# Split-off count blocks in two fp16 products with one addition each, in a graph network kernel with its blocks in DRAM

## The chip, the cores and the metric

The kernel runs on one core of a Trainium2 chip. The metric is the device time of one execution in microseconds (us). Engine names: PE is TensorE, DVE is VectorE, ACT is ScalarE, POOL is GpSimd, SP is SyncE.

## What is computed

Eight layers over 3125 nodes with 256 features and 53125 directed edges. The change touches two of them, which sum rows of neighbours over the edges (`_segment_sum`), once in the first and four times in the second. The reference, cut:

```python
def _L2_gnn_ref(x, edge_index, W, b):
    h = jnp.einsum('nd,od->no', x, W) + b
    row, col = (edge_index[0], edge_index[1])
    return jax.ops.segment_sum(h[col], row, num_segments=h.shape[0])

def _hconv(x, W, b, src, dst, n):      # twice in _L3_gnn_ref
    xt = x @ W
    ...
    m = jax.ops.segment_sum(xt[src], dst, num_segments=n) * Binv[:, None]
    out = jax.ops.segment_sum(m[dst], src, num_segments=n) * Dinv[:, None]
    return out + b
...
x = x + _L2_gnn_ref(_layernorm(x, axis=-1), edge_index, L2_gnn_W, L2_gnn_b)
x = x + _L3_gnn_ref(_layernorm(x, axis=-1), edge_index, L3_gnn_W1, L3_gnn_b1, L3_gnn_W2, L3_gnn_b2, L3_gnn_a)
```

## The kernel before

The nodes lie in 25 tiles of 128 (`NT`). The edges are counted once into 25 x 25 cells of 128x128 fp16 counts, so that a sum over neighbours is a product of cells with the feature rows, 25 products for each target tile. 27 more blocks of 128x128 counts (`SPILL`) hold what was split off from full cells; which source tile and which target tile each belongs to is known only at run time, from a table of int32 in SBUF (`T.spill`, two rows of 32 places, the first 27 in use). Other tables are read in the same way: `starti` in five groups of five values, `bt_dst` in groups of ten. Cells and split-off blocks are staged in DRAM (`cells`: `by_src_cells`, `by_dst_cells`).

The feature rows are kept as two fp16 halves in `parts` (or `means`), one tile beside the other: the high half at column `X_HIGH`, then a column of ones that counts the edges, then at `X_LOW` the rest, scaled up by 2048 (`LOW_UP`). A tile ends at `X_END`.

`dense_aggregate` (line 1522) makes one such sum over all 25 target tiles. It runs five times in the program, in this order: at 3442 us with a tail that transposes the cells as well (`flipped`), at 4190 us, at 4373 us, at 4590 us and at 4773 us. The first, third and fifth have a `Tail`, which normalizes finished tiles and starts the next layer; the first and fifth count no edges. Each aggregate has two stages:

- The split-off stage (lines 1584 to 1591 on PE, 1652 to 1655 on DVE). `spill`, all 27 blocks, is loaded by one DMA; DVE clears `acc` meanwhile (line 1640). Then, in three groups of nine (`FIVE` = 9), `loaded` (line 1007) puts nine tile numbers into registers, on PE the sources, on DVE the targets; each group is one TENSOR_LOAD instruction on each engine. For each block PE makes two products with the same block as weights, the high half into `po[..., 0, :]` and the low half into `po[..., 1, :]`, and DVE adds both into `acc` in two instructions (`add`, line 1645): first low/2048 (line 1647), then high (line 1650).
- The main stage: for each target tile PE makes 25 products with the high halves and 25 with the low ones, DVE adds the two sums, and `finish` and the tail follow.

PE and DVE run ahead of one another by the `OUT` buffers of `po`: 2 in the first aggregate, 4 in the second and fourth, 3 in the third and fifth. `summed` counts what PE has finished, `kept` what DVE has taken. Each engine runs its own instructions in program order. In the fifth aggregate `hyper_finish` gives POOL one long instruction, `y<-y,bias` (line 529), that starts as soon as its bias is loaded.

Of the kernel before, what the change touches and what calls it, by code (L numbers as in the profile page):

```python
# [9 lines left out]
F16 = mybir.dt.float16  # L10
ALU = mybir.AluOpType
ACT = mybir.ActivationFunctionType
AX = mybir.AxisListType

P = 128
N = 3125
D = 256
NT = -(-N // P)
# [13 lines left out]
HEADS = 4  # L32
HD = D // HEADS
TW = D + HEADS
X_HIGH, X_LOW, X_END = 0, D + 2, 2 * D + 2
LOW_UP = 2048.0
TOP_EXP = 14
PADKEY = NP_
# [26 lines left out]
def ds(a, n):  # L65
    return bass.ds(a, n)
# [558 lines left out]
def norm_product(k, ctx, weights, bias, width, y=False, yT=False, out=None, table=None, attention=None,  # L625
# [90 lines left out]
    def scalar(act):  # L716
        act.wait_ge(var, 1)
        act.activation(rstd[:], rstd[:], ACT.Sqrt).then_inc(root, 1)
        act.sem_inc(taken, 2)
        if scalar_keeps:  # L720
            act.sem_inc(kept, banks)

        def take(t, h):
            act.wait_ge(turned, t + 3)
            act.wait_ge(prod, (t + 1) * nblk)
            if yT:
                act.activation(k.yT[:, :, ds(t * P, P)], pst[:, h, 0:KC, :], ACT.Copy)
            act.activation(yt[h][:], pst[:, h, 0:KC, :], ACT.Copy).then_inc(taken, 1)  # L728

        def lower(t, h):  # L730
            act.wait_ge(kept, t + 1 + banks)
            act.activation(parts[:, ds(t, 1), X_LOW:X_END], rest[h][:], ACT.Copy, scale=LOW_UP).then_inc(lowered, 1)
        if parts is not None:
            act.sem_inc(lowered, 2)
            take(0, 0)
            take(1, 1)
            lower(0, 0)
            with act.Fori(0, (NT - 3) // 2) as i:
                for q in (1, 2):
                    take(i * 2 + q + 1, (q + 1) % 2)  # L740
                    lower(i * 2 + q, q % 2)
            take(NT - 1, 0)
            lower(NT - 2, 1)
            lower(NT - 1, 0)
            return
        if not scalar_keeps:
            by_parity(act, take)
            return

        def keep(i, h):  # L750
            t = i * 2 + h
            wait(act, stored[h], i * 16)
            for j in range(nblk):
                act.wait_ge(prod, t * nblk + j + 1 + ahead)
                act.activation(row[h][:, j * bw:(j + 1) * bw],
                               acc[:, h if nblk == 1 else j, 0:bw], ACT.Copy).then_inc(kept, 1)

        def pair(i):
            for h in range(2):
                take(i * 2 + h + 1, 1 - h)  # L760
                keep(i, h)
        act.wait_ge(filled, 1)
        take(0, 0)
        pair(0)
        with act.Fori(0, (NT // 2 - 2) // 2) as i:
            for q in (1, 2):
                pair(i * 2 + q)
        pair(NT // 2 - 1)
        keep(NT // 2, 0)
# [25 lines left out]
    def vector(dve):  # L795
        if yT:
            dve.memset(k.yT[:, :, NP_:], 0.0)
        if parts is not None:
            dve.memset(parts[:, :, D:X_LOW], 1.0)
        statistics(dve)  # L800

        def normalize(t, h):
# [56 lines left out]
class Tail:  # L859
# [29 lines left out]
    def start(self, dve):  # L889
        if self.yT:  # L890
            dve.memset(self.k.yT[:, :, NP_:], 0.0)
        if self.parts is not None:
            dve.memset(self.parts[:, :, D:X_LOW], 1.0)
        if self.hyper is not None:
            dve.wait_ge(self.hyper.loaded, 32)

# [81 lines left out]
    def lower(self, act, t):  # L978
        if self.parts is not None:
            act.wait_ge(self.kept, t + 1)  # L980
            act.activation(self.parts[:, t:t + 1, X_LOW:X_END], self.rest[t % 2][:], ACT.Copy,
                           scale=LOW_UP).then_inc(self.lowered, 1)


# [537 lines left out]
def dense_aggregate(k, ctx, cells, side, T, parts, acc, finish, flipped=None, tail=None, counted=True):  # L1522
# [7 lines left out]
    wide = 512 if counted else D  # L1530
    ones = 1 if counted else 0
    block = [sb(f"block{i}", [P, NT, P], F16) for i in range(DEEP)]
    spill = sb("spilled", [P, SPILL, P], F16)
    po = ps("po", [P, OUT, 2, wide])
    got = [k.dma_sem(f"dense_got{i}") for i in range(DEEP)]
    sgot = k.dma_sem("dense_spilled")
    summed, kept = k.sem("dense_summed"), k.sem("dense_kept")
    into, of = side, 1 - side
    FIVE = 9
    if flipped is not None:  # L1540
        idh = sb("idh", [P, P], F16)
        turned = [sb(f"turned{i}", [P, SPILL, P], F16) for i in range(2)]
# [26 lines left out]
    def tensor(pe):  # L1569
# [11 lines left out]
        if flipped is not None:  # L1581
            pe.wait_ge(named, 1)
            flip_blocks(0, spill, SPILL)
        for s in range(0, SPILL, FIVE):
            at = loaded(k, mybir.EngineType.PE, T.spill[0:1, of, s:s + FIVE], 0, NT - 1)
            for j in range(FIVE):
                n = s + j
                pe.wait_ge(kept, n + 1)
                for v in range(2):
                    mm = product(po[:, n % OUT, :, :], v, spill[:, n, :], at[j], True, True)  # L1590
                mm.then_inc(summed, 1)
        for t in range(NT):
            n = SPILL + t
            pe.wait_ge(got[t % DEEP], 16 * (t // DEEP + 1))
# [44 lines left out]
    def vector(dve):  # L1639
        dve.memset(acc[:], 0.0)  # L1640
        dve.sem_inc(kept, OUT)
        if tail is not None:
            tail.start(dve)
        dve.drain()
        def add(n, into):
            dve.wait_ge(summed, n + 1)
            dve.scalar_tensor_tensor(out=into[:, :, 0:D], in0=po[:, n % OUT, 1:2, 0:D], scalar=1.0 / LOW_UP,  # L1647
                                     in1=into[:, :, 0:D], op0=ALU.mult, op1=ALU.add)
            dve.drain()
            dve.tensor_tensor(into[:, :, 0:D + ones], into[:, :, 0:D + ones], po[:, n % OUT, 0:1, 0:D + ones], ALU.add)  # L1650
            dve.drain().then_inc(kept, 1)  # L1651
        for s in range(0, SPILL, FIVE):
            at = loaded(k, mybir.EngineType.DVE, T.spill[0:1, into, s:s + FIVE], 0, NT - 1)
            for j in range(FIVE):
                add(s + j, acc[:, ds(at[j], 1), :])
        for t in range(NT):
            if tail is not None and t >= 3:
                tail.keep(dve, t - 3)
            add(SPILL + t, acc[:, t:t + 1, :])
            finish(dve, t, acc[:, t:t + 1, :])  # L1660
            if tail is not None:
                tail.normalize(dve, t)
        if tail is not None:
            for t in range(NT - 3, NT):
                tail.keep(dve, t)
# [10 lines left out]
def means_finish(k, ctx, parts):  # L1676
# [5 lines left out]
    def finish(dve, t, sums):  # L1682
        h = t % 2
        if t == 0:
            dve.memset(parts[:, :, D:X_LOW], 1.0)
        high, rate = parts[:, t:t + 1, X_HIGH:D], count[h][:, :, 0]
        dve.tensor_scalar(count[h][:], sums[:, :, D:D + 1], 1.0, None, ALU.max)
        dve.drain()
        dve.reciprocal(count[h][:], count[h][:])
        dve.drain()  # L1690
        dve.tensor_scalar(high, sums[:, :, 0:D], rate, None, ALU.mult)
        dve.drain()
        dve.scalar_tensor_tensor(out=rest[h][:], in0=sums[:, :, 0:D], scalar=rate, in1=high,
                                 op0=ALU.mult, op1=ALU.subtract)
        dve.drain()
        dve.tensor_scalar(parts[:, t:t + 1, X_LOW:X_END], rest[h][:], LOW_UP, None, ALU.mult)
    return finish


# [1046 lines left out]
```

## Time and profile before

| | us |
|---|---|
| Median of 3 runs | 5206.7 |
| Lowest and highest of the 3 | 5205.6, 5207.05 |
| The profiled execution | 5211.98 |
| Its span in the trace | 5210.2 |
| PE busy in the span | 3677.4 |
| DVE busy in the span | 2397.3 |
| Mean granted TensorE clock (1 is full speed) | 0.778 |

The span is the time from the first to the last record of the profiled execution. It is one execution, 5.3 us above the median of the runs. Busy times are sums over the whole program, whose stages are bound by different engines; so what a change is worth is read in its own stage.

### The profile page before, as it was taken

The numbers are of one execution on the slowest core, as the hardware profiler recorded it, in microseconds if no ns is written. First come the engines' busy times: TensorE is split into PE (matmuls) and PEld (weight loads), VectorE is DVE, ScalarE is ACT, GpSimd is POOL, SyncE is SP. The second block draws the span as 40 slices with busy tenths as digits, with TensorE's granted clock in tenths as the row PEclk, the third lists the DMA queues.
The fourth block names the chain that finished last, engine by engine and source line by source line (L and its number), as shares of the span: only waits on it lengthen the run. The fifth ranks groups of instructions, "written<-read, shape, count | busy, mean of one in ns | idle before, by whom it ended". The sixth has DMA issues, their size and how long they took to land. (4 is left out here: it accounts for less than half of the span.)

```text
span 5210.2 us, 79730 instructions
## 1 busy us (share of the span) xinstructions
PE 3677.4 (71%) x22693; PEld 2854.2 (55%) x22694; DVE 2397.3 (46%) x7724; ACT 1353.4 (26%) x3470; POOL 1731.4 (33%) x1822
## 2 busy tenths in 40 slices
PE   5410066665299999444566668879899877977988
PEld 2310044442188875233445556659788756856877
DVE  6930155556521120799545541244322354554672
ACT  0000245551022223355333323225322200100122
POOL 4777676661677740000677720000000000001010
PEclk6555577776579999555777768869899988988999
DMA  2000133331100013111555520027200023323310
GB/s 98 21 3 3 50 100 97 97 98 32 36 4 3 3 37 148 58 61 60 134 148 148 147 42 13 2 76 223 65 0 0 2 96 106 127 93 106 128 42 25
DMA packets 307157, 356.07 MB, mean 68 GB/s; under 512 B 224241, under 2 KB 255303, under 8 KB 305409
## 3 DMA queue, kind: packets, MB, share of 16 engines
q1 hardware_dynamic: 237312, 233.68, 14.2%
q0 software_dynamic: 69632, 119.86, 9.3%
q8 instruction: 96, 1.57, 0.1%
q14 instruction: 117, 0.95, 0.1%
HBM read 273.77 MB, written 100.96 MB: 72 GB/s over the span
## 5 line engine op out<-in xcount | busy, mean ns | idle before, releaser
L1027 POOL DMA_INDIRECT rows<-table,meta_src x440 | 416.7, 947 | 731.0 <-PEq L1096 597.2
L415 POOL DMA_INDIRECT slots_src<-meta_dst,row_src x440 | 432.7, 983 | 260.8 <-issue 133.7
L2187 PEld LDWEIGHTS ph<-yT,w 128*128 128x128 f32 x4048 | 488.0, 193 | 42.0 <-issue 32.8
L2187 PE MATMUL ph<-yT,w 128*128 (+1 forms) x4048 | 503.3, 278 | 8.1 <-ACTq L2218 4.4
L1027 POOL DMA_INDIRECT rows<-table,meta_dst x440 | 416.7, 947 | 192.4 <-issue 100.0
L2234 ACT ACTIVATE h<-ph,b 128x128 f32<-128x128 f32 x1000 | 285.9, 368 | 704.2 <-PE pm L2192 610.6
L415 POOL DMA_INDIRECT slots_dst<-pay,row_dst x416 | 401.5, 965 | 186.7 <-issue 126.4
L2265 DVE TENSOR_TENSOR hm<-h,pm 128x512 f32<-128x512 f32 x200 | 137.5, 687 | 632.5 <-ACT h L2234 632.5
L1090 PE MATMUL pacc<-rows,oh 128*128 128x256 f32 x880 | 300.9, 495 | 174.9 <-DMA rows<-table,meta_src 158.2
L1572 PE MATMUL po<-parts,block 128*128 128x256 f16 (+1 forms) x3750 | 417.7, 273 | 1.1 <-DVEq L1651 1.1
L2207 PE MATMUL po<-w,hm 128*128 128x256 f32 x1600 | 398.8, 392 | 0.8 <-DVE hm L2265 0.8
L1797 PE MATMUL pacc<-rows,oh 128*128 128x260 f32 x880 | 313.8, 504 | 115.7 <-DVE acc L1930 66.1
L1572 PEld LDWEIGHTS po<-parts,block 128*128 128x128 f16 x3750 | 363.4, 97 | 49.9 <-issue 1.8
L1090 PEld LDWEIGHTS pacc<-rows,oh 128*128 128x128 f32 x880 | 203.2, 247 | 228.4 <-issue 173.0
L701 PE MATMUL acc<-w,yt 128*128 128x448 f32 (+3 forms) x900 | 314.3, 492 | 4.2 <-ACT yt L728 3.3
L2207 PEld LDWEIGHTS po<-w,hm 128*128 128x128 f32 x1600 | 287.5, 189 | 52.7 <-DVE hm L2265 1.0
L1159 DVE TENSOR_TENSOR acc<-acc,pacc 128x256 f32 x440 | 185.2, 421 | 272.6 <-PE pacc L1090 226.5
L1797 PEld LDWEIGHTS pacc<-rows,oh 128*128 128x128 f32 x880 | 194.3, 242 | 191.9 <-DVE acc L1930 98.7
L1478 PE MATMUL pcells<-shot,dhot 128*128 128x128 bf16 x1072 | 160.6, 285 | 187.4 <-DVE shot L1463 86.8
L934 POOL COPY y<-tail_tile 128x256 f32<-128x256 f32 x50 | 20.1, 402 | 800.1 <-DVE tail_tile L923 800.1
L1572 PE MATMUL po<-means,block 128*128 128x256 f16 (+1 forms) x2500 | 285.0, 274 | 1.1 <-DVEq L1651 1.1
L1647 DVE SCALAR_TENSOR_TENSOR acc<-po,acc 128x256 f32 (+1 forms) x260 | 110.4, 425 | 356.3 <-PE po L1572 309.5
(430 smaller groups left out, 5996.8 us busy)
## 6 DMA issues: line engine op xcount, KB each, us to landing
block<-cells_src SPq DMA_DIRECT2D x75, 800.0 KB, 4.4
block<-cells_dst SPq DMA_DIRECT2D x50, 800.0 KB, 4.3
table<-row SPq DMA_DIRECT2D x25, 896.0 KB, 3.6
segments<-stage SPq DMA_DIRECT2D x163, 128.0 KB, 1.7
cells_src<-segments SPq DMA_DIRECT2D x652, 32.0 KB
cells_dst<-turned SPq DMA_DIRECT2D x25, 800.0 KB, 5.4
w<-in_f_w SPq DMA_DIRECT2D x4, 2048.0 KB, 9.6
rows<-table,meta_dst POOLq DMA_INDIRECT x440, 2.8
```

The costliest lines, as they stand in the source:

```text
L415: pool.indirect_dma_start(out=S.slots, out_offset=bass.IndirectOffsetOnAxis(ap=S.row[:, c:c + 1], axis=0), in_=pay[:, c, :], in_offset=Non ...
L701: mm = pe.matmul(into, yt[h][:, c, :], w[:, c, part], start=(c == 0), stop=(c == KC - 1 and bias is None))
L1027: pool.indirect_dma_start(out=rows[:, slot, :], out_offset=None, in_=table, in_offset=bass.IndirectOffsetOnAxis(ap=idx[:, n, field:field + ...
L1090: pe.matmul(pacc[:, n % 4, 0:D], oh[h][:, j, :], rows[:, n, :], start=True, stop=True).then_inc(rdone, 1)
L1159: dve.tensor_tensor(acc[:, ds(bs[j], 1), 0:D], acc[:, ds(bs[j], 1), 0:D], pacc[:, n % 4:n % 4 + 1, 0:D], ALU.add).then_inc(added, 1)
L1478: pe.matmul(pc[:, ds(at[j], 1), :], dhot[:, n % RING, :], shot[:, n % RING, :], start=False, stop=True, skip_group_check=True).then_inc(do ...
L1572: return pe.matmul(out[:, n, 0:w], lhs, parts[:, ds(t, 1), a:a + w], start=first, stop=last)
L1797: pe.matmul(pacc[:, n % 4, 0:TW], oh[h][:, j, :], rows[:, n, :], start=True, stop=True).then_inc(rdone, 1)
L2187: mm = pe.matmul(ph[g % 2][:, j, :], w1[:, c, n * P:(n + 1) * P], k.yT[:, c, ds(t * P, P)], start=(c == 0), stop=(c == KC - 1))
L2207: mm = pe.matmul(po[:, q, 0:D], hm[g % 2][:, j, :], w2[:, g * G + j, :], start=(g == 0 and j == 0), stop=False)
L2234: mm = act.activation(h[g % 2][:, j, :], ph[g % 2][:, j, :], func, bias=b1[:, g * G + j:g * G + j + 1])
L2265: dve.tensor_tensor(hm[g % 2][:], h[g % 2][:], pm[g % 2][:], ALU.mult).then_inc(gated, 1)
```

## The change

The split-off stage now makes one sum in PSUM from both halves. DVE first makes a copy of the 27 blocks divided by 2048, `spill_low`. For each block PE multiplies that copy with the low half (times 2048), starting a sum in PSUM, and the block itself with the high half, ending it. DVE adds that sum into `acc` in one instruction (`add_high`, line 1650 of the changed kernel) instead of two. PE starts when the copy is ready (`halved`); its wait stands ahead of its first register load. The tile numbers come in four groups of 7, 7, 7 and 6 (`FEW`). The low half has two more columns, of zeros, so that its product has the width of the high one with its column of ones: a tile of `parts` is now 516 instead of 514 fp16 wide. The main stage is as before.

```diff
-X_HIGH, X_LOW, X_END = 0, D + 2, 2 * D + 2
+X_HIGH, X_LOW, X_END = 0, D + 2, 2 * D + 4
...
             dve.memset(parts[:, :, D:X_LOW], 1.0)
+            dve.memset(parts[:, :, X_LOW + D:X_END], 0.0)
...
-    spill = sb("spilled", [P, SPILL, P], F16)
+    spill, spill_low = sb("spilled", [P, SPILL, P], F16), sb("spilled_low", [P, SPILL, P], F16)
...
-    FIVE = 9
+    FEW = 7
...
-        for s in range(0, SPILL, FIVE):
-            at = loaded(k, mybir.EngineType.PE, T.spill[0:1, of, s:s + FIVE], 0, NT - 1)
-            for j in range(FIVE):
+        pe.wait_ge(halved, 1)
+        for s in range(0, SPILL, FEW):
+            at = loaded(k, mybir.EngineType.PE, T.spill[0:1, of, s:min(s + FEW, SPILL)], 0, NT - 1)
+            for j in range(len(at)):
                 n = s + j
                 pe.wait_ge(kept, n + 1)
-                for v in range(2):
-                    mm = product(po[:, n % OUT, :, :], v, spill[:, n, :], at[j], True, True)
-                mm.then_inc(summed, 1)
+                pe.matmul(po[:, n % OUT, 0, 0:D + ones], spill_low[:, n, :], parts[:, ds(at[j], 1), X_LOW:X_LOW + D + ones],
+                          start=True, stop=False)
+                pe.matmul(po[:, n % OUT, 0, 0:D + ones], spill[:, n, :], parts[:, ds(at[j], 1), X_HIGH:D + ones],
+                          start=False, stop=True).then_inc(summed, 1)
...
+        def add_high(n, into):
+            dve.tensor_tensor(into[:, :, 0:D + ones], into[:, :, 0:D + ones], po[:, n % OUT, 0:1, 0:D + ones], ALU.add)
+            dve.drain().then_inc(kept, 1)
+
...
-            dve.tensor_tensor(into[:, :, 0:D + ones], into[:, :, 0:D + ones], po[:, n % OUT, 0:1, 0:D + ones], ALU.add)
-            dve.drain().then_inc(kept, 1)
-        for s in range(0, SPILL, FIVE):
-            at = loaded(k, mybir.EngineType.DVE, T.spill[0:1, into, s:s + FIVE], 0, NT - 1)
-            for j in range(FIVE):
-                add(s + j, acc[:, ds(at[j], 1), :])
+            add_high(n, into)
+        dve.wait_ge(sgot, 16)
+        dve.tensor_scalar(spill_low[:], spill[:], 1.0 / LOW_UP, None, ALU.mult)
+        dve.drain().then_inc(halved, 1)
+        for s in range(0, SPILL, FEW):
+            at = loaded(k, mybir.EngineType.DVE, T.spill[0:1, into, s:min(s + FEW, SPILL)], 0, NT - 1)
+            for j in range(len(at)):
+                dve.wait_ge(summed, s + j + 1)
+                add_high(s + j, acc[:, ds(at[j], 1), :])
```

How it moves instructions, at the start of the fifth aggregate. On DVE before, from the clearing of `acc` on (`yT` is a part of the tail; each ISA row works out the address of a tile from a register, and its wait is for PE's sum):

```order
L1640 MEMSET acc 128x6500
L891 MEMSET yT 128x2x128
L1009 TENSOR_LOAD spill
L1647 ISA [waits dense_summed_292]
L1647 SCALAR_TENSOR_TENSOR acc<-po,acc 128x256
L1650 TENSOR_TENSOR acc<-acc,po 128x256
```

On DVE now, the same place:

```order
L1644 MEMSET acc 128x6500
L892 MEMSET yT 128x2x128
L1660 TENSOR_SCALAR spilled_low<-spilled 128x3456 [waits dense_spilled_295]
L1011 TENSOR_LOAD spill
L1650 ISA [waits dense_summed_296]
L1650 TENSOR_TENSOR acc<-acc,po 128x256
```

The scaled copy stands between the clearing and the first register load, with a wait for the DMA of `spilled`; of the two instructions for a block one is left. Where a group of tile numbers ends, seven blocks on, DVE now has:

```order
L1650 ISA [waits dense_summed_296]
L1650 TENSOR_TENSOR acc<-acc,po 128x256
L1011 TENSOR_LOAD spill
L1650 ISA [waits dense_summed_296]
L1650 TENSOR_TENSOR acc<-acc,po 128x256
```

The next register load stands between two additions, as it stood before, after seven blocks instead of nine.

On PE before, the first instructions of the fifth aggregate:

```order
L1009 TENSOR_LOAD spill [waits dense_spilled_291]
L1572 ISA [waits dense_kept_293]
L1572 MATMUL po<-means,spilled 128x256
L1572 ISA
L1572 MATMUL po<-means,spilled 128x256
```

On PE now, the same place:

```order
L1011 TENSOR_LOAD spill [waits dense_halved_298,dense_spilled_295]
L1592 ISA [waits dense_kept_297]
L1592 MATMUL po<-means,spilled_low 128x256
L1594 ISA
L1594 MATMUL po<-means,spilled 128x256
```

The first register load, and with it every product behind it, now waits for the scaled copy (`dense_halved`) besides the DMA; the order of the halves is turned round, the count of products is the same.

## Rows read from the trace of the kernel before

**Rows 1.** Page, costliest groups: line, engine, operation, tiles, count, busy us, mean ns, idle

```profile
L1572 PE MATMUL po<-parts,block 128*128 128x256 f16 (+1 forms) x3750 | 417.7, 273 | 1.1 <-DVEq L1651 1.1
L1647 DVE SCALAR_TENSOR_TENSOR acc<-po,acc 128x256 f32 (+1 forms) x260 | 110.4, 425 | 356.3 <-PE po L1572 309.5
```

**Rows 2.** Busy time by stretch: PE, PEld, DVE, ACT, POOL, PEclk, DMA share, GB/s

```profile
3449.95:3483.39 33.44, 14.72 (x52) 5.26 (x50) 21.34 (x51) 0.64 (x2) 0.00 (x0) 0.50 0.15 52
4198.31:4230.41 32.10, 13.44 (x46) 4.87 (x47) 20.37 (x48) 0.00 (x0) 0.00 (x0) 0.50 0.05 20
4381.10:4414.04 32.94, 14.11 (x48) 5.05 (x49) 21.23 (x50) 0.00 (x0) 0.00 (x0) 0.50 0.12 49
4598.27:4630.06 31.79, 13.48 (x46) 4.83 (x46) 20.38 (x48) 0.00 (x0) 0.00 (x0) 0.50 0.05 22
4780.63:4813.75 33.12, 14.01 (x48) 5.10 (x49) 21.14 (x50) 0.00 (x0) 7.93 (x1) 0.50 0.09 37
```

**Rows 3.** Timeline, second aggregate, split-off stage: start, us, engine, operation

```profile
4199.96 0.42 DVE L1650 TENSOR_TENSOR acc<-acc,po 128x257 f32 x1
4200.55 0.61 PE L1572 MATMUL po<-parts,spilled 128*128 x2 [0.55 <-DVEq L1651]
4200.61 0.42 DVE L1647 SCALAR_TENSOR_TENSOR acc<-po,acc 128x256 f32 x1 [0.23 <-issue]
```

**Rows 4.** Timeline, second aggregate, DVE at the end of a group of nine

```profile
4208.01 0.42 DVE L1650 TENSOR_TENSOR acc<-acc,po 128x257 f32 x1
4210.76 0.42 DVE L1647 SCALAR_TENSOR_TENSOR acc<-po,acc 128x256 f32 x1 [2.33 <-issue]
```

**Rows 5.** Register loads by line, durations in ns min/median/max

```profile
L1009 DVEq TENSOR_LOAD <-spill x1: 861/861/861, 4197.3 to 4197.3; - x1
L1009 DVEq TENSOR_LOAD <-spill x1: 2067/2067/2067, 4208.5 to 4208.5; - x1
L1009 DVEq TENSOR_LOAD <-starti x5: 604/1180/1185, 1335.0 to 1342.0; - x5
L1002 DVEq TENSOR_LOAD <-bt_dst x44: 1069/1810/2320, 646.6 to 1238.8; - x44
```

**Rows 6.** Timeline, second aggregate, from the clearing of acc to the first addition

```profile
4191.74 5.47 DVE L1640 MEMSET acc<- 128x6500 f32 x1 [3.51 <-issue]
4195.89 1.89 PE L1572 MATMUL po<-parts,spilled 128*128 x8 [8.74 <-issue]
4198.31 0.42 DVE L1647 SCALAR_TENSOR_TENSOR acc<-po,acc 128x256 f32 x1 [1.09 <-PE po L1572]
```

**Rows 7.** Timeline, end of the split-off stage: second aggregate, then the first

```profile
4230.41 1.64 PEld L1572 LDWEIGHTS po<-parts,block 128*128 128x128 f16 x9 [0.90 <-issue]
3483.39 2.65 PEld L1578 LDWEIGHTS pturn<-idh,block 128*128 128x128 f16 x25
```

**Rows 8.** Groups by shape, DVE TENSOR_SCALAR: busy us, mean ns of one

```profile
L307 DVE TENSOR_SCALAR masks<-bucket 128x416 bf16<-128x416 bf16 x26 | 4.7, 258 | 0.1
L1687 DVE TENSOR_SCALAR count<-acc 128x1 f32<-128x1 f32 x50 | 7.6, 152 | 5.8
```

**Rows 9.** Timeline: POOL beside DVE, in the last aggregate, the last network, the start

```profile
4774.88 13.69 POOL L529 TENSOR_TENSOR y<-y,bias 128x6400 f32<-128x6400 f32 x1 [590.84 <-DMA slope<-in_g_a]
4991.14 13.75 POOL L2245 TENSOR_TENSOR x<-x,y 128x6400 f32<-128x6400 f32 x1 [10.92 <-SPq L156]
5000.19 4.85 DVE L2614 SCALAR_TENSOR_TENSOR own<-wall,wt,lower 128x128 bf16<-128x128 f32 x1
5.14 1.78 POOL L227 MEMSET meta_dst<- 128x472 f32 x2 [0.15 <-POOLq L224]
5.08 2.07 DVE L366 TENSOR_SCALAR tile<-raw 128x416 int32<-128x416 int32 x1 [3.77 <-DMA raw<-in_edges]
```

**Rows 10.** Busy time by stretch (columns as in rows 2), second aggregate, first tile

```profile
4230.41:4233.40 2.99, 2.96 (x14) 2.09 (x15) 2.24 (x6) 0.00 (x0) 0.00 (x0) 0.50 0.03 5
4233.40:4237.54 4.14, 4.14 (x39) 3.67 (x38) 0.31 (x1) 0.00 (x0) 0.00 (x0) 1.00 0.00 0
```

More of the change, by code:

```diff
@@ L731, in lower @@
             act.wait_ge(kept, t + 1 + banks)
-            act.activation(parts[:, ds(t, 1), X_LOW:X_END], rest[h][:], ACT.Copy, scale=LOW_UP).then_inc(lowered, 1)
+            act.activation(parts[:, ds(t, 1), X_LOW:X_LOW + D], rest[h][:], ACT.Copy, scale=LOW_UP).then_inc(lowered, 1)
         if parts is not None:
@@ L893, in start @@
             dve.memset(self.parts[:, :, D:X_LOW], 1.0)
+            dve.memset(self.parts[:, :, X_LOW + D:X_END], 0.0)
         if self.hyper is not None:
@@ L980, in lower @@
             act.wait_ge(self.kept, t + 1)
-            act.activation(self.parts[:, t:t + 1, X_LOW:X_END], self.rest[t % 2][:], ACT.Copy,
+            act.activation(self.parts[:, t:t + 1, X_LOW:X_LOW + D], self.rest[t % 2][:], ACT.Copy,
                            scale=LOW_UP).then_inc(self.lowered, 1)
@@ L1536, in dense_aggregate @@
     sgot = k.dma_sem("dense_spilled")
-    summed, kept = k.sem("dense_summed"), k.sem("dense_kept")
+    summed, kept, halved = k.sem("dense_summed"), k.sem("dense_kept"), k.sem("dense_halved")
     into, of = side, 1 - side
-    FIVE = 9
+    FEW = 7
     if flipped is not None:
@@ L1685, in finish @@
             dve.memset(parts[:, :, D:X_LOW], 1.0)
+            dve.memset(parts[:, :, X_LOW + D:X_END], 0.0)
         high, rate = parts[:, t:t + 1, X_HIGH:D], count[h][:, :, 0]
@@ L1695, in finish @@
         dve.drain()
-        dve.tensor_scalar(parts[:, t:t + 1, X_LOW:X_END], rest[h][:], LOW_UP, None, ALU.mult)
+        dve.tensor_scalar(parts[:, t:t + 1, X_LOW:X_LOW + D], rest[h][:], LOW_UP, None, ALU.mult)
     return finish
```

## The prediction

> **What bounds the kernel now.** I read the page first, for what the split-off blocks share with the rest. The product at line 1572 is among the costliest groups, but nearly all of it is the main stage; the addition at line 1647 has 260 instructions and 309.5 us of idle time ahead of it that PE's sums end [rows 1]. So in the main stage DVE waits for PE, and an addition saved there would bring nothing. The split-off stage must be read by itself.
>
> The stretches from the first addition of each aggregate to the moment at which PE gets its buffer for the main stage are 33.44, 32.10, 32.94, 31.79 and 33.12 us long, 163.4 us together, with PE busy for less than half and a granted clock of 0.50, its lower level, 1.2 GHz [rows 2]. The timeline says who sets the pace. DVE's addition at line 1650 starts 0.65 us before the next block's at 1647, and PE's two products start 0.17 us after 1650 has ended, because they wait for the buffer it frees [rows 3]. A block costs DVE 0.50 + 0.65 = 1.15 us: 0.42 in each instruction, 0.08 between them, 0.23 between blocks for the drain, the wait and the address. PE is behind it and waits. Where a group of nine tile numbers ends, DVE's next addition starts 2.75 us after the last one instead of 0.65 [rows 4]: 2.10 more, which is the register load, 2.07 [rows 5]. The main stage begins right after: in the second aggregate its first weight load starts at 4230.41, once the 24th block of 27 is added and frees the first of the four buffers, in the first aggregate 25 transposes start after the last split-off pair [rows 7]. So the time of this stage lies whole on the path.
>
> **The change, part by part.**
>
> *One addition fewer.* A block then costs DVE 0.42 + 0.23 = 0.65 us instead of 1.15. PE has to keep up. Two products take 0.61 us until the second is done [rows 3]; from the end of an addition I count 0.17 to PE's start, 0.61, and 0.1 to DVE's start, 0.88 us. With two buffers DVE does another block meanwhile, 0.23 + 0.42 + 0.23 = 0.88 us: just even. With three or four buffers there is room. I take 0.65 for all, and 0.70 as the upper bound for the first aggregate, which adds 1.2 us.
>
> *Four groups instead of three.* Loads of nine numbers take 0.86 us for the group at byte 0 of the table's row, 2.07 for those at bytes 36 and 72. `starti` (five values, every 20 bytes) takes 0.60 or 1.18, `bt_dst` (ten, every 40 bytes) 1.07 or 2.32 [rows 5]. I read it so: a group that starts at a multiple of 16 bytes is read four values at a time, any other one by one at 0.23 us each. The new groups start at bytes 0, 28, 56 and 84, so the last three are read one by one: 1.62, 1.62 and 1.40 us. With 0.03 beside each, DVE loses 4.73 us between blocks; before it lost 2 x 2.10 = 4.20. The other reading, that the first load of a stage is quick for its place, gives the same here.
>
> So the stretch becomes, for four buffers (24 blocks), 23 x 0.65 + 0.42 + 4.73 + 0.17 = 20.3 us, and for three (25 blocks) 20.9 us. In the first aggregate the last pair is released after 25 additions too and the transposes start 0.25 later: 21.2 us. Gains: 33.44 - 21.2 = 12.2; 32.10 - 20.3 = 11.8; 32.94 - 20.9 = 12.0; 31.79 - 20.3 = 11.5; 33.12 - 20.9 = 12.2. **Together 59.7 us.**
>
> *The scaled copy and the later start.* Now DVE clears `acc` until 4197.21 and adds 1.10 us later [rows 6], since PE has begun to fill its buffers beside the clearing. After the change nothing is filled. The copy has 3456 fp16 elements a partition. The nearest row of its kind, 16 bits in and out from SBUF, takes 258 ns for 416 elements; one of one element takes 152 [rows 8]. Their difference, 0.255 ns an element, gives 0.15 + 0.88 = 1.03 us, which I take; the upper bound is the clearing's pace, 5.47 us for 6500 elements, 2.9 us. Then in a row: 0.08 to start, 1.03, 0.15 to signal, PE's load of seven numbers from byte 0 (four reads, 1.07 as the ten of `bt_dst`), 0.12 to the first product, 0.61 + 0.1 to DVE: 3.2 us after the clearing, so 2.1 us more in each aggregate. DVE's own load is hidden behind PE's. **Cost 10.5 us.** The DMA of the blocks is no part of it: PE has multiplied by them from 4195.89 on, ahead of the clearing's end [rows 6].
>
> *The fifth aggregate.* There POOL runs `y<-y,bias` from 4774.88 for 13.69 us, until 4788.57; the clearing ends beside it. Two rows show what DVE does when POOL holds something it needs. A line 2614 instruction with two inputs in SBUF took 4.85 us, where the others of its line take 0.35, and ended 0.15 us after POOL's line 2245 had; a TENSOR_SCALAR with one input in SBUF (line 366) took 2.07 for 416 elements and ended 0.23 us after two POOL memsets [rows 9]. The scaled copy is a TENSOR_SCALAR from SBUF to SBUF. I take it to be held until 4788.57 and to end at about 4789.5 instead of 4780.7: **8.8 us more**. The additions today aren't held, since one input of each is in PSUM.
>
> The Trainium skill says the same as a rule: "SBUF — State Buffer", section "Who interferes with whom", has DVE and GpSimd share a port pair, locked for a whole instruction, and names tensor_scalar among the operations of DVE that take it in their fast modes. It speaks against this edit in this one place; the rows above agree. Without the lock the sum would be 8.8 us better.
>
> *The rest.* The zeros, 25 x 2 elements a partition, stand before the stages or in `finish`, beside PE's products. PE makes as many products as before; 257 columns instead of 256 change nothing that the waits show.
>
> **Sum:** 59.7 - 10.5 - 8.8 = 40.4 us. The profiled execution (5211.98) would be 5171.6; the median of the runs, 5206.7, which is 0.1% lower, becomes **5166.3 us**.
>
> **The clock** can move this. In the second aggregate it stayed at its lower level for 2.99 us of the main stage, in which 14 products ran where 4.14 us at the upper one took 39 [rows 10]. So the low start costs 1.5 us an aggregate. A denser stage of products could raise the clock before the main stage begins, or the shift could lengthen the low start by as much.
>
> **The rivals.**
>
> *The lock doesn't hold* (the copy runs beside POOL): 5166.3 - 8.8 = 5157.5 us. For it: line 366 stood beside memsets, not beside an addition. Against it: both rows of DVE that overlap long POOL work were held.
>
> *The clock rises in the split-off stage*: PE's two products fill 0.61 of 0.65 us instead of 1.15. Five times 1.5 us: 5159 us. Against it: the loads leave PE idle for 1.6 us every seven blocks.
>
> *The round trip sets the pace*: if DVE gets each sum only when PE has seen the buffer freed, a block takes 0.88 us and not 0.65: 5 x 24 x 0.23 = 28 us, 5194 us. Against it: this needs one buffer's worth of overlap less than the counts give.
>
> *Slower: the main products.* Their moving rows now lie 1032 bytes apart instead of 1028, and there are 6250 of them (3750 in [rows 1], 2500 more from `means`), all on the path. They start about 0.106 us apart at the upper clock (39 in 4.14 us) [rows 10]. This decides from 40.4 / 6250 = 6.5 ns each, or 6%; at 10% (11 ns) it costs 69 us: 5235 us. Nothing in the trace shows a pace that hangs on that distance; I can't exclude it.
>
> *It doesn't do what it says*: the order of instructions shows one addition a block, so no.
>
> **How the numbers follow.** The forecast, held copy and unchanged clock start, gets 0.64; the copy that isn't held 0.11; the clock 0.14; the round trip 0.06; slower products 0.03; something dearer that leaves it within 0.2%, 0.02. About 0.2% is what a measurement of this kernel can tell from no change, 10.4 us. The range goes down to 5153 for the copy not held with a little help of the clock, and up to 5181: the dearer copy, 4 x 1.9 = 7.5 us, the two buffers 1.2, clock starts longer by 1.2 each, 6. Faster 0.95, same 0.02, slower 0.03.
>
> **What would show it.** Right: in the split-off stages additions 0.65 us apart; gaps of 1.6 us in them, after 7, 14 and 21 blocks; the stretches of [rows 2] near 20 to 21 us; the copy near 1.0 us in four aggregates and near 10 us in the fifth, where it ends just after POOL. Wrong: additions 0.88 us or more apart; a copy of 1 us beside POOL; a granted clock above 0.50 in those stretches; main tiles longer than before.

## The result, and the profile after

The changed kernel takes 5170.57 us (median of 4 runs, 5170.02 to 5176.25), the kernel before beside it 5206.88: a ratio of 0.9932, 95% interval 0.9920 to 0.9944, 36.3 us less. The prediction was 5166.3 us, in a range of 5153 to 5181.

The profiled execution took 5170.02 us, with a span of 5168.2. From it, the five split-off stages, as in [rows 2]: busy time by stretch from each first addition to the first weight load behind the stage (PE, PEld, DVE, ACT, POOL, granted clock, DMA share, GB/s).

```profile
3445.11:3467.16 22.05, 14.23 (x51) 5.32 (x50) 10.65 (x26) 0.00 (x0) 0.00 (x0) 0.52 0.20 69
4184.60:4205.30 20.70, 12.16 (x52) 5.78 (x51) 10.18 (x24) 0.00 (x0) 0.00 (x0) 0.58 0.00 0
4360.05:4380.99 20.94, 14.16 (x52) 5.57 (x50) 10.61 (x25) 0.00 (x0) 0.00 (x0) 0.50 0.06 26
4567.77:4588.41 20.64, 13.09 (x52) 6.09 (x51) 10.18 (x24) 0.00 (x0) 0.00 (x0) 0.50 0.00 1
4751.39:4772.25 20.86, 14.05 (x52) 5.56 (x50) 10.53 (x25) 0.00 (x0) 0.00 (x0) 0.50 0.00 0
```

They last 105.2 us together, 58.2 less than the 163.4 of [rows 2]; the sum had 103.6. DVE has half of its instructions left, PE all of its products. The granted clock is still 0.50 in three of the stages. In the second it stood at 1.00 for 3.4 us in between. In the first it did so for the first 0.74 us only, the end of a rise that began ahead of the stage.

The timeline of the second aggregate shows the pace of DVE, the answer to [rows 3], and the end of a group, the answer to [rows 4]:

```profile
4192.53 0.42 DVE L1650 TENSOR_TENSOR acc<-acc,po 128x257 f32 x1 [0.23 <-PE po L1594]
...
4193.13 0.40 PE L1592 MATMUL po<-parts,spilled_low 128*128 x1
4193.18 0.42 DVE L1650 TENSOR_TENSOR acc<-acc,po 128x257 f32 x1 [0.23 <-PE po L1594]
...
4195.13 0.42 DVE L1650 TENSOR_TENSOR acc<-acc,po 128x257 f32 x1 [0.23 <-issue]
...
4197.43 0.42 DVE L1650 TENSOR_TENSOR acc<-acc,po 128x257 f32 x1 [1.88 <-PE po L1594]
```

Additions are 0.65 us apart (4192.53 to 4193.18) where a block took 1.15. At the end of a group the next one starts 2.30 us after the last, 1.65 more than the pace. In the first aggregate, with two buffers, the same view:

```profile
3446.40 0.42 DVE L1650 TENSOR_TENSOR acc<-acc,po 128x256 f32 x1 [0.23 <-PE po L1594]
...
3447.11 0.42 DVE L1650 TENSOR_TENSOR acc<-acc,po 128x256 f32 x1 [0.28 <-PE po L1594]
```

Here the distance is 0.71 us, and the next 0.65: DVE waits 0.23 and 0.28 us for PE by turns.

The register loads by line, as in [rows 5] (min, median, max in ns):

```profile
L1011 PEldq TENSOR_LOAD <-spill x20: 1065/1582/1711, 3443.3 to 4766.5; - x20
L1011 DVEq TENSOR_LOAD <-spill x20: 1030/1512/1639, 3443.3 to 4768.2; - x20
```

The shortest, 1.03 us, are those of the first groups. The others take 1.4 to 1.7.

The start of the second aggregate in the timeline, as in [rows 6]:

```profile
4175.80 5.47 DVE L1644 MEMSET acc<- 128x6500 f32 x1 [3.51 <-issue]
4181.36 1.06 DVE L1660 TENSOR_SCALAR spilled_low<-spilled 128x3456 f16<-128x3456 f16 x1
...
4183.84 0.39 PE L1592 MATMUL po<-parts,spilled_low 128*128 x1 [12.63 <-issue]
...
4184.60 0.42 DVE L1650 TENSOR_TENSOR acc<-acc,po 128x257 f32 x1 [2.18 <-PE po L1594]
```

From the end of the clearing (4175.80 + 5.47) to the first addition 3.33 us pass where it was 1.10. The copy takes its 1.06 us, PE stands until its registers are loaded, and the DMA of the blocks ends no wait.

The group of the copy (count, durations in ns as above), and the timeline of the fifth aggregate with POOL beside it:

```profile
L1660 DVE TENSOR_SCALAR spilled_low<-spilled x5: 1060/1060/9834, 3442.2 to 4739.4; 128x3456 f16<-128x3456 f16 x5
```

```profile
4734.64 13.67 POOL L529 TENSOR_TENSOR y<-y,bias 128x6400 f32<-128x6400 f32 x1 [566.54 <-DMA slope<-in_g_a]
...
4739.39 9.83 DVE L1660 TENSOR_SCALAR spilled_low<-spilled 128x3456 f16<-128x3456 f16 x1
4750.63 0.10 PEld L1592 LDWEIGHTS po<-means,spilled_low 128*128 128x128 f16 x1 [22.96 <-issue]
...
4751.39 0.42 DVE L1650 TENSOR_TENSOR acc<-acc,po 128x256 f32 x1 [2.16 <-PE po L1594]
```

In four aggregates the copy takes 1.06 us, the smallest and the median. In the fifth it takes 9.83 and ends at 4749.22, 0.91 us behind POOL's addition (4734.64 + 13.67 = 4748.31). The Trainium skill, "SBUF — State Buffer", section "Who interferes with whom", has a shared port pair locked for the whole instruction; this pair of rows agrees, with 9.83 against 1.06 us.

Where the time went, part by part, from the marks in the two timelines (us; "to the addition" counts from the end of the clearing, "low clock" is the time for which the granted clock stays at 0.50 after a main stage has begun; the fifth main stage runs to the end of the program):

| aggregate | to the addition, before / after | split-off stage | main stage to the next clearing | low clock |
|---|---|---|---|---|
| 1 | 1.35 / 3.30 | 33.44 / 22.05 | 708.35 / 708.64 | 2.48 / 2.58 |
| 2 | 1.10 / 3.33 | 32.10 / 20.70 | 144.04 / 145.84 | 2.99 / 5.14 |
| 3 | 1.18 / 3.44 | 32.94 / 20.94 | 177.67 / 177.98 | 3.68 / 3.52 |
| 4 | 1.08 / 3.32 | 31.79 / 20.64 | 143.74 / 145.15 | 2.69 / 4.32 |
| 5 | 1.35 / 12.35 | 33.12 / 20.86 | 396.37 / 395.91 | 3.33 / 1.38 |
| sum of the changes | +19.7 | -58.2 | +3.3 | |

The sum is -35.2 us, against -36.3 between the medians. The two profiled executions differ by 6.8 us more, all of it ahead of the first aggregate, where the two kernels differ only in the distance of the rows and the zeros; the start of that aggregate lay anywhere from 3435.9 to 3443.2 us in the traces of all kernels here, so I count nothing of it. The main stages gave back 3.3 us, half of it in the second. There the granted clock, the answer to [rows 10], stayed down for longer:

```profile
4205.30:4210.44 5.14, 5.11 (x25) 3.59 (x25) 1.27 (x3) 0.00 (x0) 0.00 (x0) 0.50 0.01 3
4210.44:4212.44 2.00, 2.00 (x20) 1.75 (x19) 0.00 (x0) 0.00 (x0) 0.00 (x0) 1.00 0.00 0
```

Its lower level held for 5.14 us instead of 2.99.

### The profile page after: what moved, and what is told of

Same layout as the page of the kernel before. It is cut to its first block and busy times, and to the rows that moved or that the text cites. A ratio compares the mean times of both kernels' runs of the same rounds, so it can differ in the third digit from the quotient of the medians.

```text
span 5168.2 us, 79493 instructions
## 1 busy us (share of the span) xinstructions
PE 3669.2 (71%) x22693; PEld 2852.1 (55%) x22694; DVE 2355.2 (46%) x7599; ACT 1351.8 (26%) x3470; POOL 1727.8 (33%) x1822
## 5 line engine op out<-in xcount | busy, mean ns | idle before, releaser
L1464 DVE TENSOR_SCALAR dhot<-ciob,keys 128x128 bf16<-128x128 bf16 x1072 | 288.4, 269 | 0.1
L1465 DVE TENSOR_SCALAR shot<-ciob,locals 128x128 bf16<-128x128 bf16 x1072 | 288.4, 269 | 0.0
```

What stands on the lines that cost most here:

```text
L1464: dve.tensor_scalar(dhot[:, n % RING, :], iob[:], keys[:, n:n + 1], None, ALU.is_equal)
L1465: mm = dve.tensor_scalar(shot[:, n % RING, :], iob[:], locals_[:, n:n + 1], None, ALU.is_equal)
```

## The experiments

All times are medians; each ratio is to the kernel before, run beside it on the same chip, with its 95% interval. The kernels are the changed one with one edit unless it says otherwise. The runs come from several chips, on which the kernel before took 5206.7 to 5208.9 us; so about 2 us of a difference between medians of two experiments can be the chip.

**Is it the second addition?** Theory A (the sum of the prediction) lets DVE's two instructions set the pace, theory B the round trip or the products. A second instruction that adds nothing goes back in for each block; PE's products stay as the change made them:

```diff
+        def add_nothing(n, into):
+            dve.scalar_tensor_tensor(out=into[:, :, 0:D], in0=po[:, n % OUT, 0:1, 0:D], scalar=0.0,
+                                     in1=into[:, :, 0:D], op0=ALU.mult, op1=ALU.add)
+            dve.drain()
...
-                add_high(s + j, acc[:, ds(at[j], 1), :])
+                here = acc[:, ds(at[j], 1), :]
+                add_nothing(s + j, here)
+                add_high(s + j, here)
```

> The changed kernel with DVE's second instruction for each split-off block put back, adding zero times the sum, so that the sums stay as they are. Theory A (DVE's instructions set the pace of the stage): 0.50 us more for each of the 24 to 25 blocks, 12 us an aggregate, 60 us in all: near 5231 us, slower than the kernel before by the copy, the lock and the fourth group (about 20 to 25 us). Rival B (the register loads and the round trip between the engines set it, and the saving came from one sum in PSUM in place of two): less than 30 us more.

Measured: 5237.07 us, ratio 1.0059 (1.0042 to 1.0076), 66.5 more than the change. DVE in the second aggregate's timeline:

```profile
4200.54 0.42 DVE L1650 TENSOR_TENSOR acc<-acc,po 128x257 f32 x1
...
4201.19 0.42 DVE L1654 SCALAR_TENSOR_TENSOR acc<-po,acc 128x256 f32 x1 [0.23 <-issue]
...
4201.70 0.42 DVE L1650 TENSOR_TENSOR acc<-acc,po 128x257 f32 x1
```

The pace is 1.16 us a block again, and the stages last 34.12, 32.78, 33.55, 32.48 and 33.83 us, 166.8 together: 61.6 more. The remaining 5 us lie outside; the low clock of the main stages adds up to 22.2 us instead of 16.9. With one product in place of two the other side is tested: the high half alone goes into the sum, so the low halves of the split-off blocks are missing in the output.

```diff
-                pe.matmul(po[:, n % OUT, 0, 0:D + ones], spill_low[:, n, :], parts[:, ds(at[j], 1), X_LOW:X_LOW + D + ones],
-                          start=True, stop=False)
                 pe.matmul(po[:, n % OUT, 0, 0:D + ones], spill[:, n, :], parts[:, ds(at[j], 1), X_HIGH:D + ones],
-                          start=False, stop=True).then_inc(summed, 1)
+                          start=True, stop=True).then_inc(summed, 1)
```

> The changed kernel without the product of the scaled copy with the low half for the split-off blocks: that part of the sums is left out. PE then needs half the time for a block. Theory A (DVE sets the pace where there are three or four buffers, the round trip in the first aggregate with two): the stages of the second to fifth aggregates stay at 20.7, 20.9, 20.6 and 20.9 us within 0.3, and the first falls from 22.05 to 21.2. Rival B (the round trip counts everywhere: PE is named as what ends DVE's wait in 87 additions): all stages fall by more than 1 us.

Measured: 5177.2 us in a single run. The first two stages, in the view of [rows 2]:

```profile
3451.40:3472.81 21.41, 9.04 (x26) 2.60 (x25) 10.56 (x26) 0.00 (x0) 0.00 (x0) 0.50 0.21 70
4190.01:4210.70 20.69, 8.25 (x26) 2.41 (x25) 10.17 (x24) 0.00 (x0) 0.00 (x0) 0.50 0.00 0
```

Half of the products gone, and the stages last 21.41, 20.69, 20.92, 20.62 and 20.87 us. Only the first, with two buffers, is shorter, by 0.64. So with three or four buffers PE does not set the pace, and with two its second product adds 0.6 us to a stage. The run is not faster than the change, but longer by 6.6: its first clearing comes 6.3 us later (3442.6 instead of 3436.3), ahead of anything that the edit touches, and its low clock adds up to 22.1 us instead of 16.9. One run tells no more.

**What does a register load cost?** In groups of eight (bytes 0, 32, 64, 96) or of nine, as before the change:

```diff
-    FEW = 7
+    FEW = 8
```

> The changed kernel with groups of 8, 8, 8 and 3 tile numbers instead of 7, 7, 7 and 6 (FEW = 8); still four register loads a stage. Theory A (a group that starts at a multiple of 16 bytes is read four values at a time): all groups now start at bytes 0, 32, 64 and 96, so the loads of eight take about 0.59 us (as the loads of eight numbers of another table do) and the last about 0.35 to 0.6, where they took 1.51 on DVE. Each stage loses three stalls of about 1.0 us and 0.45 us at its start: about 3.5 us a stage, 17 us in all, near 5153 us. Rival B (the first load of a stage is quick for its place, the others cost 0.22 us a number): loads of 1.8 us, 0.2 us more each for two and 0.7 less for the last, no change within 1 us. Of the clock neither says anything; each stage can end up to 1.5 us better or worse by where the clock rises.

```diff
-    FEW = 7
+    FEW = 9
```

> The changed kernel with three groups of nine again (FEW = 9), the sizes of the kernel before. Theory A (starts at a multiple of 16 bytes): loads of 0.85 us at byte 0 and 2.07 at bytes 36 and 72, two stalls instead of three: 0.5 us less between the blocks and 0.2 less at the start, 0.7 us a stage, 3 to 4 us in all, near 5167 us. So the fourth group costs little, and it is the start of a group, not their number, that made groups of eight 18 us faster. Rival B (fewer numbers in one load are what helps): three loads of nine cost more than four of seven, slower than 5171 us.

Measured: eights 5152.31 us, ratio 0.9896 (0.9879 to 0.9912), 18.3 less than the change; nines 5164.95, ratio 0.9918 (0.9901 to 0.9934), 5.6 less. The register loads by line, for the eights:

```profile
L1011 PEldq TENSOR_LOAD <-spill x20: 587/593/782, 3443.3 to 4749.7; - x20
L1011 DVEq TENSOR_LOAD <-spill x20: 593/599/762, 3443.4 to 4751.4; - x20
```

and for the nines:

```profile
L1011 DVEq TENSOR_LOAD <-spill x15: 837/2061/2077, 3448.2 to 4764.0; - x15
```

All 20 loads are short, wherever they stand in the stage: 0.60 us for the fifteen of eight values, 0.76 for the five of three values that end a stage. Of the nines only the load at byte 0 is short (0.84 to 0.86). So it is the starting byte and not the place in the stage that makes a load long: of my two readings of [rows 5] the first. The count matters beside it. From byte 0, seven values take 1.03 to 1.08 us, more than eight (0.60) or nine. That fits the first reading too, with four values in one read and the rest one by one: four reads for seven values, two for eight, three for nine or for three. The stages of the eights last 90.1 us, 15.1 less, and the first additions come 2.4 us earlier in all: 17.5 of the 18.3. For the nines it is 2.8 and 0.9 us. The other 1.9 of their 5.6 I can't place (the low clock is 1.7 us shorter, 15.2); the spread of the changed kernel's own runs is 6.

**What does the late start cost?** PE's first register load moves ahead of its wait for the copy:

```diff
-        pe.wait_ge(halved, 1)
         for s in range(0, SPILL, FEW):
             at = loaded(k, mybir.EngineType.PE, T.spill[0:1, of, s:min(s + FEW, SPILL)], 0, NT - 1)
+            if s == 0:
+                pe.wait_ge(halved, 1)
```

> The changed kernel with PE's wait for the scaled copy moved behind its first register load. Theory A (copy, load and first product lie in a row on the path): the load of 1.06 us goes beside the clearing, and DVE's first addition comes 2.2 us after the clearing instead of 3.3; but DVE's own first load (1.03 us) then sets it as much, since it starts after the copy: 1.0 us a stage, 5 us in all, near 5166 us. Rival B (the start is covered by something else, DVE's own load): no change of the first addition.

Measured: 5168.29 us, ratio 0.9923 (0.9906 to 0.9939), 2.3 less, which the medians alone do not tell from nothing. The timeline of the second aggregate does:

```profile
4185.15 1.06 DVE L1661 TENSOR_SCALAR spilled_low<-spilled 128x3456 f16<-128x3456 f16 x1
...
4186.40 0.39 PE L1593 MATMUL po<-parts,spilled_low 128*128 x1 [11.40 <-DVEq L1662]
...
4187.52 0.42 DVE L1651 TENSOR_TENSOR acc<-acc,po 128x257 f32 x1 [1.31 <-PE po L1595]
```

PE starts 0.19 us after the copy's end instead of 1.42. But the addition now comes 1.12 us behind PE's first product instead of 0.76. The row gives PE as what it waited for; in the 1.31 us between copy and addition lies DVE's own load of 1.03 us too, which had been hidden behind PE's and now ends about last. In the five aggregates the first additions come 4.0 us earlier.

**The held copy.** POOL waits for the copy before its long addition:

```diff
+    k.halved = halved
...
         pool.wait_ge(H.loaded, 32)
+        pool.wait_ge(k.halved, 1)
         pool.tensor_tensor(k.y[:]
```

> The changed kernel, but POOL's y<-y,bias of the fifth aggregate waits until DVE's scaled copy is done. Theory A (POOL's instruction held the copy): the copy takes 1.06 us in all five aggregates instead of 9.83 in the fifth, which ends 8.8 us earlier: near 5162 us, and the second half of POOL's 13.7 us beside DVE's additions changes nothing, since they read one input from PSUM. Rival B (the copy was slow for another reason, the DMAs of the blocks that land then): it still takes 9.8 us, no change. Rival C (POOL then holds up DVE's additions, which write to SBUF): additions of more than 0.42 us for 13.7 us, and less than 4 us gained.

Measured: 5164.57 us, ratio 0.9917 (0.9900 to 0.9933), 6.0 less. The copy's group:

```profile
L1662 DVE TENSOR_SCALAR spilled_low<-spilled x5: 1059/1060/1060, 3448.1 to 4745.5; 128x3456 f16<-128x3456 f16 x5
```

All five take 1.06 us, and the fifth first addition comes 3.57 us after the clearing instead of 12.35: 8.8 us, the predicted size. The additions, now beside POOL's instruction, keep their pace: the stage lasts 20.86 us as before. From the fifth clearing to the end 8.1 us are gone; the low clock of the fifth main stage is 3.35 us long instead of 1.38. So POOL's instruction beside it is the cause of the long copy, since nothing but POOL's place was changed. That it holds the copy until its end, and does not merely slow it, is read from the two ends 0.91 us apart.

**Are the wider rows slower?** The kernel before, with only the distance between tiles of `parts` changed (three more lines, not shown, keep the low half 256 wide):

```diff
-X_HIGH, X_LOW, X_END = 0, D + 2, 2 * D + 2
+X_HIGH, X_LOW, X_END = 0, D + 2, 2 * D + 4
...
```

> The kernel before with nothing but rows of 516 instead of 514 fp16 in parts and means. Theory A: no change within 5 us of the kernel before, main tiles 5.40 us apart as before. Rival B (the distance of the rows changes the pace of the 6250 main products): a change of 6250 times the difference, 6 us for each nanosecond; and it would explain why the main stages of the second and fourth aggregates gave back 1.8 and 1.4 us.

Measured: 5209.52 us, ratio 1.0002 (0.9992 to 1.0012). The upper end is 6.2 us, or 1 ns for each of the 6250 products. The slower rival needed 6.5 ns to undo the gain. In its trace the main stages are 1.8 us longer together than in the kernel before, and the low clock adds up to 16.3 us instead of 15.2.

**Towards a better version.** Groups of eight, POOL behind the copy, PE's load ahead of its wait, and the copy between two parts of the clearing (14 tiles ahead of it, 11 behind), so that PE's first products run beside the second part:

```diff
-        dve.memset(acc[:], 0.0)
         dve.sem_inc(kept, OUT)
+        dve.memset(acc[:, 0:14, :], 0.0)
+        dve.wait_ge(sgot, 16)
+        dve.tensor_scalar(spill_low[:], spill[:], 1.0 / LOW_UP, None, ALU.mult)
+        dve.drain().then_inc(halved, 1)
+        dve.memset(acc[:, 14:NT, :], 0.0)
```

> What the runs point to, together: groups of eight; POOL's y<-y,bias after the scaled copy; PE's first load ahead of its wait; and DVE clears 14 tiles of acc, makes the copy (its DMA has landed by then), and clears the other 11, so that PE fills its buffers beside the second clearing. Theory: 18 us from the groups, 8.8 from POOL, and the first addition about 1.2 us after the clearing and the copy end, so 1.6 us less than with groups of eight alone in each aggregate, 8 us: near 5136 us. Rival (the DMA of the blocks lands later than 14 tiles' clearing, 3.1 us, ends, so that DVE waits for it): 1 us less gained in each aggregate, near 5140 us.

Measured: 5144.38 us, ratio 0.9879 (0.9863 to 0.9896). The second aggregate on DVE:

```profile
4172.14 3.09 DVE L1648 MEMSET acc<- 128x3640 f32 x1 [3.01 <-PEq L126]
4175.55 1.06 DVE L1650 TENSOR_SCALAR spilled_low<-spilled 128x3456 f16<-128x3456 f16 x1 [0.32 <-DMA spilled<-cells_dst]
...
4177.35 2.44 DVE L1652 MEMSET acc<- 128x2860 f32 x1 [0.75 <-issue]
...
4180.62 0.42 DVE L1657 TENSOR_TENSOR acc<-acc,po 128x257 f32 x1 [0.83 <-issue]
```

From the clearing's start to the addition it takes 8.48 us, and 8.33 in the kernel of eights without the split. The DMA of the blocks now ends a wait (0.32 us), 0.74 us go before the second part, and 0.83 more before the addition. The split brought nothing: over the first four aggregates this takes 8.48 to 8.99 us, against 8.30 to 8.42 in the kernel of eights. Better then to take the copy off DVE. ACT is idle there [rows 2], and makes it in two pieces while DVE clears:

```diff
+        act.wait_ge(sgot, 16)
+        for a, b in ((0, FEW), (FEW, SPILL)):
+            act.activation(spill_low[:, a:b, :], spill[:, a:b, :], ACT.Copy, scale=1.0 / LOW_UP)
+            act.drain().then_inc(halved, 1)
...
         for s in range(0, SPILL, FEW):
             at = loaded(k, mybir.EngineType.PE, T.spill[0:1, of, s:min(s + FEW, SPILL)], 0, NT - 1)
+            if s <= FEW:
+                pe.wait_ge(halved, 1 + s // FEW)
```

First in groups of seven, then with `FEW = 8`:

> The changed kernel (groups of seven) with the scaled copy made by ACT instead of DVE, in two pieces (7 blocks, then 20), each announced by itself; PE's first load stands ahead of its wait. POOL's instruction stays where it is. Theory A (what the copy costs is its place on DVE ahead of PE's first product, and what POOL holds is only what DVE asks of it): DVE's first addition comes 1.4 us after the clearing (drain and its own load of 1.03 us) in all five aggregates, instead of 3.3 in four and 12.4 in the fifth: 4 x 1.9 + 11 = 18.6 us less, near 5152 us. Rival B (POOL's instruction holds ACT's copy just as well): the fifth aggregate still starts about 10 us late, near 5161 us. Rival C (the first products then wait for ACT, whose copy of seven blocks takes more than the 2.3 us between the landing of the blocks and the end of the clearing): the first addition stays 2 us or more behind the clearing.

> The same with groups of eight. Theory: both savings add, 18 us from the groups and 18.6 from the copy, the latter with DVE's first load of 0.6 us instead of 1.03, so a first addition 1.0 us behind the clearing: near 5134 us, 10 us better than the combination before it, in which the copy stayed on DVE between two clearings and brought nothing at the start. Rival (with the loads short, the round trip of PE and DVE sets the pace behind each group): above 5140 us.

Measured: sevens 5156.88 us, ratio 0.9901 (0.9885 to 0.9918); eights 5140.11, ratio 0.9867 (0.9851 to 0.9884). With sevens, the copy's group (min, median, max in ns):

```profile
L1631 ACT ACTIVATE spilled_low<-spilled x10: 950/1643/2337, 3442.1 to 4733.7; 128x896 f16<-128x896 f16 x5, 128x2560 f16<-128x2560 f16 x5
```

and the timeline of the fifth aggregate:

```profile
4728.60 5.47 DVE L1652 MEMSET acc<- 128x6500 f32 x1 [2.42 <-issue]
...
4730.14 13.72 POOL L529 TENSOR_TENSOR y<-y,bias 128x6400 f32<-128x6400 f32 x1 [559.66 <-DMA slope<-in_g_a]
...
4735.62 0.42 DVE L1658 TENSOR_TENSOR acc<-acc,po 128x256 f32 x1 [1.27 <-PE po L1595]
```

The median lies midway between the ends, so all five small pieces took 0.95 us and all five large ones 2.34. POOL runs its long addition beside the fifth copy without holding it: the first addition comes 1.54 us after the clearing, in the five aggregates 7.3 us together instead of 25.7. With eights the gap to the forecast of 5134 has two parts. The low clock adds up to 23.4 us instead of 16.3, and the first stage lasts 20.97 us instead of 19.34. There PE stands ahead of its second group:

```profile
3456.79 0.39 PE L1593 MATMUL po<-parts,spilled_low 128*128 x1 [2.35 <-issue]
```

PE was not waiting for another engine there: its register load took that time. The loads by line in this place, and the stretches before and during them (columns as in [rows 2]):

```profile
L1011 PEldq TENSOR_LOAD <-spill x1: 2444/2444/2444, 3454.1 to 3454.1; - x1
L1011 DVEq TENSOR_LOAD <-spill x1: 1937/1937/1937, 3455.1 to 3455.1; - x1
3450.00:3453.00 3.00, 2.50 (x9) 0.84 (x8) 1.98 (x5) 2.95 (x4) 0.00 (x0) 0.50 0.00 0
3454.50:3456.50 2.00, 0.00 (x0) 0.00 (x0) 0.42 (x1) 0.00 (x0) 0.00 (x0) 0.50 1.02 279
```

Loads of eight values take 0.60 us everywhere else in this kernel. While these two ran, all 16 DMA engines were busy (share 1.02). With the copy on ACT, ACT takes the first transposed blocks later, and their way to DRAM and the next load of cells (`cells_dst<-turned`, `block<-cells_src`) are issued 3 us into the stage, at 3453.01, where the kernel of eights issues them ahead of it (3443.82, first addition at 3444.69). With sevens the same happens: PE's load takes 3.95 us, and the first stage lasts 23.86 us instead of 22.05. That the transfers lengthen the loads is what the rows suggest; no run moves them to test it.

**Does the clock hang on how little PE does in the split-off stages?** The same kernel, with one useless product behind each pair in the second to fourth aggregates, where `po` has a free half:

```diff
                           start=False, stop=True).then_inc(summed, 1)
+                if counted:
+                    pe.matmul(po[:, n % OUT, 1, 0:D], spill[:, n, :], parts[:, 0:1, X_HIGH:D], start=True, stop=True)
```

> The fastest version so far (copy on ACT, groups of eight) with one more product behind each pair of the split-off blocks, in the second, third and fourth aggregate only; its sum goes to a part of PSUM that nobody reads in that stage. It computes nothing new; it keeps PE at work between the pairs. Theory (the main stages start at the clock's lower level because PE did little before them, and each microsecond of that costs half a microsecond): the granted clock rises inside these three stages, their main stages start at the upper level where they stood 3.5, 4.8 and 4.5 us at the lower one, and each is 1.7 to 2.4 us shorter, 6 us in all: near 5134 us. The first and fifth aggregates, without the filler, keep 1.4 to 5.5 us of the lower level. Rival A (the waits for the register loads keep the clock down whatever stands between them): the clock stays at 0.50 up to the main stage, no gain. Rival B (the filler stands in the way of the next pair): additions more than 0.65 us apart, stages 1 us longer or more.

Measured: 5130.50 us (5 runs, 5127.22 to 5135.08), ratio 0.9851 (0.9838 to 0.9865), the lowest of this case; the interval just touches that of the kernel without the extra products. The medians are 9.6 us apart; each against the kernel before on its own chip (5208.87 and 5206.74), it is 7.5. Busy time by stretch: the second aggregate's split-off stage and 5 us behind it, then the fifth, which has no extra product:

```profile
4180.44:4197.63 17.19, 12.83 (x72) 5.60 (x71) 10.17 (x24) 0.02 (x1) 0.00 (x0) 0.90 0.11 44
4197.63:4202.63 5.00, 4.97 (x46) 4.39 (x47) 1.27 (x3) 0.00 (x0) 0.00 (x0) 1.00 0.00 0
4714.98:4733.16 18.18, 14.23 (x52) 5.28 (x51) 10.53 (x25) 1.35 (x1) 7.42 (x1) 0.50 0.13 54
4733.16:4737.00 3.84, 3.81 (x19) 2.65 (x20) 0.84 (x2) 0.00 (x0) 0.00 (x0) 0.50 0.00 0
```

Granted clock 0.90 over the stage and 1.00 behind it, against 0.50 in the fifth. The stages are as long as without the extra products (17.19, 18.21, 17.14 us). The main stages behind the three take 143.04, 175.35 and 142.72 us instead of 144.71, 178.23 and 144.89: 6.7 us less. The two traces differ by 11.5 us, of which 5.2 lie ahead of the first aggregate.

## Why the prediction was right

- **The second addition.** Right as a mechanism and in size. 0.65 us a block was forecast and seen; the stages lost 58.2 us where I had 59.7, and the addition put back cost 61.6.
- **Two buffers.** 0.65 was taken, 0.70 kept as the bound. The truth lay between, 0.65 and 0.71 by turns, or 0.68: 22.05 us in the first aggregate, where the sum had 21.2 and the bound makes 22.4. With the high half alone 0.64 of these 0.85 us are gone, so most of it is PE.
- **Four groups.** 1.65 us a gap, as forecast for seven numbers from a byte that is no multiple of 16. The reading by 16 bytes was one of two that gave the same sum; the groups of eight decided for it.
- **The copy and the late start.** 1.06 us against 1.03; 10.5 us forecast for five aggregates, without the lock; 19.7 less the 8.8 below leaves 10.9.
- **The lock.** 8.8 forecast; both together 19.3, measured 19.7. With POOL moved, 8.8 us came back.
- **The main stages** were the term that was off. I had them unchanged, and kept a longer clock start in the range only. They gave back 3.3 us, nearly all in the second and fourth. Over all kernels the second main stage took between 143.04 us with no low clock and 146.00 with 5.5 us of it, and lay at 144.0 to 144.7 for 2.1 to 3.6 us: about half a microsecond for each one at the lower level. At that rate the 3.8 us of longer low clock in the second and fourth make about 2 of their 3.2 us. Over all five aggregates the low clock is only 1.8 us longer (16.9 instead of 15.2), which makes 0.9 of the 3.3. The rest is open. The wider rows may be a part of it, by the 1.8 us in their own trace, but one trace each does not show it. Which build gets which start I could not tell ahead.

The rivals fell: the copy was held (9.83 us); additions were not 0.88 us apart; wider rows cost nothing that can be measured. The clock did rise in two of the stages, as the second rival wanted, but was back at 0.50 before the main stages began, and brought nothing. So of the signs named for "wrong" two were there, a granted clock above 0.50 (0.52 and 0.58) and longer main stages; the main stages cost 3.3 us, which left the time inside the range. The sum of the terms off by size, 1.5 in the stages, 0.4 at the start, 3.3 behind, is 5.2 us; between the medians the forecast was short by 4.3.

## What to carry to other kernels

Where two engines alternate over short pieces, find the one whose idle time is only its own overhead, and count its instructions for a piece; one fewer was worth 0.46 us for each of 135 blocks (61.6 / 135). Then look at what the saved instruction needs ahead of it: here a serial copy gave back a third of the gain, nearly half of that because a long POOL instruction held DVE, and on ACT it cost 1.3 us ahead of the additions in all five (7.3 against 6.0 before), and 1.8 in the first stage. Start what is read into registers at a multiple of 16 bytes, and read a multiple of four values.

## What the runs showed that I had not expected

- Eight register values from a multiple of 16 bytes load in 0.60 us, six or seven from another byte in 1.4 to 1.7. That was 18.3 us of this kernel, half as much as the change itself, for one digit.
- With the copy on ACT, the second register load of the first aggregate took 1.9 to 4.0 us while the DMA engines were all busy; that this is the cause is not tested.
- ACT reads and writes SBUF beside POOL's addition without being held (0.95 us for 896 elements), where DVE waits for its end.
- The granted clock at the start of a main stage changes with edits that leave PE's work alone: in the second aggregate the lower level lasted 1.8 to 5.2 us. Useless products in the thin stage ahead, hidden behind DVE, took it to nothing.
